# A two-layer perceiver block on Trainium2: VectorE instead of ScalarE copies the first half's values in the first self-attention

## The diff under test

The four copies of the first half's values leave ScalarE's list, and VectorE makes them, behind the normalising of the next rows and ahead of the maxima of the second half. The copies of the second half stay where they were, through the same new function. The waits and the signals are the same semaphores as before.

```diff
--- before.py
+++ after.py
@@ -1088,14 +1088,6 @@
                     for s in range(2):
                         act.wait_ge(fT_done, 2 * i + s - 1)
                         act.copy(fT_hi[:, :, bass.ts(2 * i + s - 2, P)], as_chunks(bank[F_BANK[s]][:, :])).then_inc(fhi_ok, 1)
-                act.wait_ge(v_done, 2 * i + 1)
-                if first:
-                    act.wait_ge(set_ok, 1)
-                for b in range(2):
-                    for a in range(2):
-                        v_pairs = bank[V_BANK[0]][SEQ * b:SEQ * (b + 1), :].rearrange("p (m a e) -> p m a e", a=2, e=HD)
-                        ins = act.copy(v_diag[0][SEQ * a:SEQ * (a + 1), b, :, a, :], v_pairs[:, :, a, :])
-                ins.then_inc(v0_ok, 1)
                 exponentials(i, 1, 0)
                 exponentials(i, 1, 1)
                 if not last:
@@ -1133,6 +1125,16 @@
                 dve.wait_ge(s_done, 4 * i + 2 * s + n + 1)
                 dve.tensor_reduce(nmax[s][:, 8 * n:8 * n + 8], bank[S_BANK[s][n]][:, :].rearrange("p (j k) -> p j k", j=8),
                                   AX_X, ALU.max, negate=True).then_inc(max_ok, 1)
+
+            def copy_values(s, done, copied, first):
+                dve.wait_ge(v_done, done)
+                if first:
+                    dve.wait_ge(set_ok, s + 1)
+                for b in range(2):
+                    for a in range(2):
+                        v_pairs = bank[V_BANK[s]][SEQ * b:SEQ * (b + 1), :].rearrange("p (m a e) -> p m a e", a=2, e=HD)
+                        ins = dve.tensor_copy(v_diag[s][SEQ * a:SEQ * (a + 1), b, :, a, :], v_pairs[:, :, a, :])
+                ins.then_inc(copied, 1)
 
             def copy_weights(i, s, n):
                 dve.wait_ge(pT_done, 4 * i + 2 * s + n + 1)
@@ -1184,6 +1186,7 @@
                 negative_maxima(i, 0, 1)
                 if not last:
                     normalise_x(2 * i + 2, i + 1)
+                copy_values(0, 2 * i + 1, v0_ok, first)
                 negative_maxima(i, 1, 0)
                 if not first:
                     for s in range(2):
@@ -1194,14 +1197,7 @@
                 negative_maxima(i, 1, 1)
                 copy_weights(i, 0, 0)
                 copy_weights(i, 0, 1)
-                dve.wait_ge(v_done, 2 * i + 2)
-                if first:
-                    dve.wait_ge(set_ok, 2)
-                for b in range(2):
-                    for a in range(2):
-                        v_pairs = bank[V_BANK[1]][SEQ * b:SEQ * (b + 1), :].rearrange("p (m a e) -> p m a e", a=2, e=HD)
-                        ins = dve.tensor_copy(v_diag[1][SEQ * a:SEQ * (a + 1), b, :, a, :], v_pairs[:, :, a, :])
-                ins.then_inc(v1_ok, 1)
+                copy_values(1, 2 * i + 2, v1_ok, first)
                 copy_weights(i, 1, 0)
                 copy_weights(i, 1, 1)
                 if not last:
```

## The program it belongs to

```python
q = (x @ Wq + bq).reshape(Bb, Nn, H, D)
k = (x @ Wk + bk).reshape(Bb, Nn, H, D)
v = (x @ Wv + bv).reshape(Bb, Nn, H, D)
q = jnp.einsum('bnhe,ei->bnhi', q, Wp)
k = jnp.einsum('bnhe,ei->bnhi', k, Wp)
scores = jnp.einsum('bnhi,bmhi->bnhm', q, k) / math.sqrt(D)
attn = jax.nn.softmax(scores, axis=-1)
out = jnp.einsum('bnhm,bmhe->bnhe', attn, v).reshape(Bb, Nn, E)
...
x = x + _L0_xattn_ref(_layernorm(x, axis=-1), ctx_1024, mask_S2_ik0, ...)
x = x + _L0_attn_ref(_layernorm(x, axis=-1), ...)
x = x + _L0_ffn_ref(_layernorm(x, axis=-1), ...)
x = x + _L1_xattn_ref(_layernorm(x, axis=-1), ctx_1024, ...)
x = x + _L1_attn_ref(_layernorm(x, axis=-1), ...)
x = x + _L1_ffn_ref(_layernorm(x, axis=-1), ...)
```

## The kernel as it stood

| | |
|---|---|
| time, median of 3 | 1086.51 us (1084.78 to 1086.65) |
| time of the profiled execution | 1084.72 us, span 1082.9 us |
| TensorE (PE) busy | 1053.9 us, 97% of the span |
| VectorE (DVE) busy | 635.0 us, 59% |
| ScalarE (ACT) busy | 347.2 us, 32% |
| GpSimd (POOL) busy | 204.4 us, 19% |
| granted TensorE clock, mean | 0.995 |
| the four values copies of the first half (L1097, 16 in all) | first at 182.8 us, last at 270.2 us, median 369 ns |

### Profiler output for the unedited kernel

One profiled execution on the slowest core, in us unless ns is written; L12 is line 12 of the kernel. 1 busy time (PEld: TensorE's weight loads), 2 busy tenths in 40 slices (PEclk: granted clock), 3 DMA queues, 4 the chain that ended last, 5 costly groups with the idle time before them and its releaser, 6 DMA issues.

```text
span 1082.9 us, 16786 instructions
## 1 busy us (share of the span) xinstructions
PE 1053.9 (97%) x6156; PEld 660.2 (61%) x6172; DVE 635.0 (59%) x1116; ACT 347.2 (32%) x984; POOL 204.4 (19%) x201
## 2 busy tenths in 40 slices
PE   9999999999999999999999999999999999999887
PEld 5556658888544444444444466657788696877333
DVE  3344346877856621357652275557866758468677
ACT  2422256566521110220001032236332524226434
POOL 0011101333222230000002511131214133040002
PEclk9999999999999999999999999999999999999998
DMA  9996802001026680025547469963000000040105
GB/s 349 378 335 220 331 1 79 2 0 40 20 95 205 118 38 1 0 84 165 168 120 266 159 210 365 367 238 117 2 1 1 2 1 0 0 156 16 59 1 77
DMA packets 68609, 129.59 MB, mean 120 GB/s; under 512 B 9424, under 2 KB 13520, under 8 KB 68176
## 3 DMA queue, kind: packets, MB, share of 16 engines
q1 hardware_dynamic: 67696, 127.38, 36.3%
q0 software_dynamic: 864, 1.57, 1.2%
HBM read 120.92 MB, written 8.01 MB: 119 GB/s over the span
## 4 chain that ended last, share of the span: by engine, by line
PE 66%; issue 11%; DVE 10%; POOL 5%; ACT 3%; SPq 2%; DMA 1%; DVEq 0%; POOLq 0%; ACTq 0%
PE bank L2126 26%; PE bank L2153 5%; PE bank L474 5%; PE bank L442 4%; PE bank L396 3%; PE bank L2362 3%; PE bank L972 2%; PE bank L1669 2%; PE bank L519 2%; PE bank L508 2%; DVE s_e L1885 2%; PE bank L2397 2%; ACT s_e L1063 2%; PE bank L494 2%; DMA x_proj<-in_x_pw_dram 1%
## 5 line engine op out<-in xcount | busy, mean ns | idle before, releaser
L2171 ACT ACTIVATE f_act<-bank,f_sgn 128x512 f32<-128x512 f32 x64 | 44.0, 687 | 261.8 <-PE bank L2126 257.3
L2126 PE MATMUL bank<-f_a_lo,f_w 128*128 128x512 f16 x512 | 115.7, 379 | 0.0
L2126 PE MATMUL bank<-f_a_hi,f_w 128*128 128x512 f16 x512 | 115.7, 379 | 0.0
L2126 PEld LDWEIGHTS bank<-f_a_lo,f_w 128*128 x512 | 50.1, 98 | 60.4
L2126 PEld LDWEIGHTS bank<-f_a_hi,f_w 128*128 x512 | 50.1, 98 | 60.2
L2226 DVE CAST f_b_hi<-f_act 128x512 f16<-128x512 f32 x32 | 26.6, 833 | 96.9 <-ACT f_act L2171 96.8
L1885 DVE TENSOR_TENSOR s_e<-s_pair,s_tables 128x512 f32<-128x512 f32 x64 | 41.4, 688 | 37.2 <-POOL s_kT L1963 21.6
L442 PE MATMUL bank<-x_cT,x_qT 128*64 128x512 f32 x256 | 58.5, 598 | 0.0
L474 PE MATMUL bank<-x_cN,x_eT 128*64 128x512 f32 x256 | 56.9, 596 | 0.0
L1767 ACT ACTIVATE s_e<-bank,s_nmax 128x64 f32<-128x64 f32 x128 | 38.1, 337 | 31.5 <-DVE s_nmax L1830 31.3
L2282 POOL TENSOR_SCALAR f_w<-f_upper_bits 128x2048 bf16<-128x2048 uint8 x16 | 31.3, 1957 | 76.1 <-PE bank L2126 76.1
(11 more groups left out here) (341 smaller groups left out, 2309.4 us busy)
## 6 DMA issues: line engine op xcount, KB each, us to landing
x_cT<-in_ctx_cols_dram SPq DMA_DIRECT2D x32, 1024.0 KB, 9.0
x_cN<-in_ctx_rows_dram SPq DMA_DIRECT2D x32, 1024.0 KB, 11.6
f_upper_bits<-in_f_w_dram SPq DMA_DIRECT2D x20, 256.0 KB, 4.1
f_row<-in_f_wg_dram SPq DMA_DIRECT2D x11, 256.0 KB, 3.2
f_long_row<-in_f_wd_dram SPq DMA_DIRECT2D x4, 704.0 KB, 6.4
f_row<-in_f_wu_dram SPq DMA_DIRECT2D x11, 256.0 KB, 3.1
f_part<-in_f_wgT_dram SPq DMA_DIRECT2D x8, 352.0 KB, 3.5
f_part<-in_f_wuT_dram SPq DMA_DIRECT2D x8, 352.0 KB, 3.2
```

Source lines behind the costliest of these rows:

```text
L2126: mm = pe.matmul(h_bank[s][:, :], weights(2 * i + s, k), part[:, k, cols], start=(n == 0 and k == 0), stop=(n == 1 and k == k_chunks - 1))
L2171: act.activation(act32[s][:, :], h_bank[s][:, :], ACT.Relu, scale=sgn[:, layer % 2:layer % 2 + 1]).then_inc(h_read, 1)
```

## On the chip

New time over old: 0.9969, so close to no change.

The changed kernel took 1082.61 us (median of 8, 1081.8 to 1084.2) against 1086.13 us for the kernel before, measured beside it (median of 8, 1084.78 to 1088.05). The ratio is 0.9969, with a 95% interval of 0.9958 to 0.998: faster by 2.2 to 4.6 us, about 3.4.

A forecast was written before the change was run, and what follows sets the result against it. TensorE, nearly always at work in the first self-attention, was held up mostly by ScalarE's exponentials; about 1.2 us saved in each of two middle turns gives 2.4 us (0.22%), so 1084.1 us, between 1082.7 and 1086.2.

The forecast's parts named there:

- The waits for the exponentials, 2.3 us in the middle turns, would go: Transposes of the second half's weights, two middle turns: TensorE's four waits for ScalarE, 2.3 us; exponentials end about 1.6 us earlier.
- VectorE's idle 1.12 and 1.20 us would swallow the new copies: VectorE's pauses after normalising: four added copies, 1.72 us, fit there; the subtraction at 241.21 and what follows stay.
- The rival that the maxima behind the copies come too late: First and last turns: late maxima cost about 0.9 us each, 1088.3 us; slower by over 0.2% had chance 0.04.
- ScalarE would be free at 241.3 and wouldn't wait for the maxima: Second half's maxima: moved from 239.32 to about 240.0 to 240.7, before ScalarE is free at 241.3 (242.87 less 1.57).
- About 1.2 us of the idle 1.3 a turn: Middle turns: about 1.2 us of TensorE's idle 1.3 goes; some 0.15 us of waiting stays at each of two weight copies.
- The first and last turn would hardly gain: Outer turns: hardly any gain, as TensorE's waits there are for VectorE's copies, which don't move.
- The stage behind would pass the gain on: Stage after the turns: its matmuls follow on without waits and should pass on the gain, 2.4 us.

## Afterwards

### Why the prediction was right

The main cause: in the two middle turns TensorE waited for the last exponentials of a row that ScalarE works off without a pause from the first half's maxima on. Taking ScalarE's four copies (1.57 us a turn) out of that row shortened each middle turn from 29.2 to 27.88 us, where the next limit lies, VectorE's copies of the weights (one pause of 0.41 or 0.42 us a turn): 2.62 us in two turns. Two runs bear it out from opposite sides. With idle copies on ScalarE in the old place the second turn was back at 29.10 us; the third came back only to 28.21, since there a second thing had changed (told below). With the copies left on ScalarE and only the row's start moved forward, by placing VectorE's sign expansion behind the first half's maxima, the middle turns took 27.89 and 27.88 us, and the ratio was 0.9968, against the change's 0.9969.

Point by point:

- *The waits for the exponentials, 2.3 us in the middle turns, would go.* They did, all four.
- *VectorE's idle 1.12 and 1.20 us would swallow the new copies.* Right. With the copies left out of the last three turns altogether, the middle turns took 27.87 and 27.89 us, no less. With the copies made twice, every turn took 0.94 to 0.97 us more, 3.8 in all, and the kernel was at 1.0008 of the time before. The room was good for one copy and not for two. The rival that the maxima behind the copies come too late and cost 0.9 us in each outer turn didn't come about.
- *ScalarE would be free at 241.3 and wouldn't wait for the maxima.* Right in the second turn. A miss in detail in the third: its row had begun 1.10 us earlier in the turn, so it was free at about 239.5 and waited 0.39 us. That costs nothing, since TensorE came to the transposes at 243.81 without a pause.
- *About 1.2 us of the idle 1.3 a turn, since 0.15 us of waiting would stay at each of two weight copies.* A little short: 1.30 and 1.32 us. The sum doesn't follow from its terms either: 1.3 less twice 0.15 is 1.0, or 2.0 us in two turns, and that 1.2 lay nearer to the measured gain is luck. One pause of 0.41 us stayed, more than the 0.3 forecast, and still the turn gained more. A pause costs more than the idle time in its row. In the third turn the listed pauses fell from 0.54 + 0.63 + 0.17 = 1.34 us to 0.41, by 0.93, but the stretch from the transposes of the next rows to the next turn fell from 6.00 to 4.68, by 1.32. The other 0.39 us lie in the matmul groups next to the pauses: together they lasted 4.89 us before and 4.64 after, and overlapped by 0.22 and 0.37 us. The trace before held the better yardstick: in its first turn, which doesn't wait for ScalarE, the same stretch goes from 186.79 to 191.47, 4.68 us, exactly what the middle turns take now. The difference of the two stretches was the gain.
- *The first and last turn would hardly gain.* They took 27.16 and 27.99 us before, and 27.17 and 28.00 after.
- *The stage behind would pass the gain on.* It starts 2.22 us earlier in the trace, and the span is 2.3 us shorter; both hold the later start of 0.38 us that lies ahead of the turns.
- *1084.1 us, 2.4 us less, between 1082.7 and 1086.2.* It was 1082.61 us, 3.4 us less by the ratio, with an interval from 2.2 to 4.6 us, in which the forecast lies. As a bare time it is just under the range; but the forecast stood on 1086.51 us for the kernel before, which took 1086.13 beside the change, and 0.9969 of 1086.51 is 1083.1. The turns account for 2.6 us; the remaining 0.8 lies within the interval and the traces show it nowhere: behind the turns they differ by less than 0.1 us (805.06 to 804.98 us up to the end of the span).

What the prediction didn't see: in the third turn ScalarE's row also started earlier. In the kernel before, VectorE's sign expansion (a subtraction that makes weights for the following network) there lost 0.86 us (3.14 us instead of 2.28) behind an addition of GpSimd, in both profiles. With the change it takes 2.28 us, and the row starts 1.10 us earlier in the turn. In the second turn the expansion loses nothing before the change, and the row starts only 0.18 us earlier with it; so the second turn is the clean test of the copies, and it gained 1.30 us. In the third turn the two effects didn't add up, as only 1.32 us could be won. The earlier start brought 0.99 us there when idle copies stood on ScalarE, which is why those gave that turn only 0.33 us back. What the copies bring there without the earlier start wasn't tried.

### What to carry to other kernels

To price a wait of TensorE, don't add up the idle figures in its rows: find a repetition of the same stretch that isn't held up, and take the difference of the two from start to start. Here one engine's unbroken row ended the wait, and two things let it end in time: taking out an operation in its middle, and an earlier start. So look for the cheapest one, here a reordering of two instruction groups on another engine. The two changes weren't tried together; either alone brought the turns to the next limit. Pauses on an engine take moved work free of charge only as far as it fits them: here one copy of 1.73 us fitted pauses of 1.12 and 1.20 us, and a second cost 0.95 us a turn.

### What the runs showed of the hardware

VectorE and GpSimd held each other up. Clear of each other, two of GpSimd's additions of 128x512 took 2.51 us together and VectorE's expansion, both of whose inputs lie in SBUF, 2.28: so it was in the kernel with the expansion moved behind the maxima. Where they met, one of the two paid about the length of what the other still had to run. In the third turn of the kernel before the expansion began 0.30 us behind an addition: the addition took 1.24 us (231.63 to 232.87) and the expansion 3.14, ending 2.20 us after it. With the change the two begin within 0.04 us of each other, and now the expansion takes 2.28 us and the addition 3.46. GpSimd's and VectorE's rows of the kernel after, third turn:

```profile
230.74 3.46 POOL L1256 TENSOR_TENSOR xres<-xres,s_out_bias 128x512 f32<-128x512 f32 x1
230.78 2.28 DVE L1184 TENSOR_TENSOR f_w<-f_upper_bits,f_lower_bits  x1
```

The Trainium skill, page "SBUF — State Buffer", section "Who interferes with whom", says that a VectorE instruction with two SBUF inputs contends with a GpSimd instruction that reads SBUF, and that "Issue order, not op shape, decides who blocks." The traces agree on both, as far as they go: the same two operations changed places as the one that pays (3.14 against 2.28 us on one side, 3.46 against 1.24 on the other). The order of issue itself can't be read from rows that begin so close together: GpSimd's begins first by 0.04 us here, and by 0.07 us in the second turn of the kernel before, and it is GpSimd that pays both times.

What turned the order was a small shift. VectorE's statistics for the next rows begin 0.71 us after the start of the two small operations (`s_fmv`) that end the statistics for the following network in the kernel before (226.14 to 226.85), and 0.45 us after with the change (225.24 to 225.69); the idle time put down to issue ahead of them went from 0.47 to 0.21 us. GpSimd's addition follows those two small operations at the same distance in both kernels, 5.49 and 5.50 us from start to start, so the expansion came 0.26 us closer to it. The cause of the shift is open. It isn't the four copies added to the loop body: in the kernel that leaves them out of the later turns, and in the one that makes them twice, the idle time was 0.21 us too.
